# A token tower in 256-token chunks: the step loop written out, the score products of a chunk in one burst, keys and V spread by copies inside SBUF, one gather instead of two

### What does this kernel compute?

```python
out = base = emb_table[token_ids]                 # 64 x 128 tokens, 256 features
for d in range(8):                                # experts by the token's domain (-1: none)
    out = out + 0.1 * (base @ W_exp[d].T @ W_proj[d].T) * (domain_map[token_ids] == d)
h = out
x = layernorm(h)                                  # attention over the 64, batch of 128
q, k, v = heads(x @ Wq.T + bq), heads(x @ Wk.T + bk), heads(x @ Wv.T + bv)   # 16 heads of 16
q = q / (sqrt(16) * exp(beta))
# key t is seen from s if s >= t and (s - t) % 4 == 0: 4 groups of 16 positions per batch entry
h = h + merge(softmax(q @ k.T + bias) @ v) @ Wo.T + bo
x = layernorm(h)
logits = x @ Wg + bg                              # 8 gates
h = h + (x @ We + be) * softmax(logits)[best]
```

### What was edited?

The step loop is written out for all 32 chunks and its counters (`stand_alone`) are gone. The keys are spread into `k_slots` by eight copies from SBUF to SBUF per chunk and V into `v_diag` by sixteen, all issued by SyncE; the operands are zeroed once by GpSimd, VectorE's four multiplications and ScalarE's sixteen copies of a chunk go, and ScalarE saves V in one instruction. In `v_diag` the 17 values of a head now lie side by side. The scores of both tiles come in one burst, in which odd blocks take the other column group, so that eight places of the array are used; masking and what follows stand at the head of the next step. The domain is a 257th word of the embedding row, so one gather brings both, and all indices are loaded at once. The expert product moves to the PSUM bank of V, and the calls in the steps of all engines are put in another order.

```diff
-IDS_LAG, LAST_LAG = -2, 5
-LOOP_FROM, LOOP_TO = 10, 30
-
-
-def run_steps(engine, step):
-
-
-    def peeled(n):
+    def __init__(self, k):
+        self.k = k
+        self.par = k % 2
+        self.quad = k % 4
+        self.pair = k // 2
+
+
+LAST_LAG = 6
+
+
+def run_steps(step):
+
+    for n in range(-1, N_CHUNK + LAST_LAG):
         step(lambda lag: Chunk(n - lag) if 0 <= n - lag < N_CHUNK else None)
 
-    for n in range(LOOP_FROM):
-        peeled(n)
-    with engine.Fori(0, (LOOP_TO - LOOP_FROM) // 4) as j:
-        for s in range(4):
-            step(lambda lag: Chunk(LOOP_FROM + s - lag, j))
-    for n in range(LOOP_TO, N_CHUNK + LAST_LAG):
-        peeled(n)
+
+def group_of(quad, block):
+
+    return quad ^ (block % 2)
...
+        k_slots = pair("k_slots", [128, 4, HALVES, CHUNK])
+        v_sb = pair("v_sb", [128, 4, 2, 4, PER_HEAD])
+
+
+        v_diag = pair("v_diag", [128, BLOCKS, 4, 2, 4, PER_HEAD])
...
-        ps_dom, ps_expert = ps[:, 4, 0:CHUNK], halves(5)
-        ps_v = halves(6)
+        ps_dom, ps_expert = ps[:, 4, 0:CHUNK], halves(6)
+        ps_v = ps[:, 6, :].rearrange("p (u t e) -> p u t e", u=4, t=2)
...
+            def spread_k(c):
+                if c.k < 2:
+                    sp.wait_ge(s_cleared, 4 * c.k + 1)
+                sp.wait_ge(k_saved, c.k + 1)
+                wait_past(sp, scores_done, c.k - 1)
+                for m in range(8):
+                    rows_of = slice(D_HEAD * m, D_HEAD * (m + 1))
+                    sp.dma_start(k_slots[c.par][rows_of, m % 4, :, :], k_t[c.par][rows_of, :, :])\
+                      .then_inc(k_spread[c.par], 16)
+
+            def spread_v(c):
+                if c.k < 2:
+                    sp.wait_ge(s_cleared, 4 * c.k + 4)
+                sp.wait_ge(v_saved, c.k + 1)
+                wait_past(sp, ctx_done, c.k - 1)
+                for b in range(BLOCKS):
+                    for u in range(4):
+                        g = group_of(u, b)
+                        sp.dma_start(v_diag[c.par][32 * g:32 * g + 32, b, u, :, :, :],
+                                     v_sb[c.par][32 * b:32 * b + 32, u, :, :, :])\
+                          .then_inc(v_spread[c.par], 16)
...
             def gather(c):
-                pool.wait_ge(ids_in[c.par], 16 * c.pair + 16)
-
+                if is_first(c):
+                    pool.wait_ge(ids_in, 16)
                 wait_past(pool, h1_saved, c.k - 1)
                 wait_past(pool, dom_cast, c.k - 1)
-                stand_alone(pool, c)
                 for t in range(2):
-                    pool.indirect_dma_start(base[c.par][:, t, :], None, emb_table,
-                                            bass.IndirectOffsetOnAxis(id_sb[c.par][:, t:t + 1], 0))\
+                    at = 2 * c.k + t
+                    pool.indirect_dma_start(base[c.par][:, t, :].bitcast(INT32), None, rows,
+                                            bass.IndirectOffsetOnAxis(id_sb[:, at:at + 1], 0))\
                         .then_inc(base_in[c.par], 16)
-                for t in range(2):
-                    pool.indirect_dma_start(dom_int[c.par][:, t:t + 1], None, domain_map,
-                                            bass.IndirectOffsetOnAxis(id_sb[c.par][:, t:t + 1], 0))\
-                        .then_inc(dom_in[c.par], 16)
 
             def cast_domains(c):
-                pool.wait_ge(dom_in[c.par], 32 * c.pair + 32)
+                pool.wait_ge(base_in[c.par], 32 * c.pair + 32)
                 wait_past(pool, dom_spread, c.k - 1)
-                stand_alone(pool, c)
-                pool.tensor_copy(dom_bf[c.par][:, :], dom_int[c.par][:, :]).then_inc(dom_cast, 1)
+                pool.tensor_copy(dom_bf[c.par][:, :], base[c.par][:, :, DIM].bitcast(INT32)).then_inc(dom_cast, 1)
+
+            def clear_spreads(p):
+
+                pool.memset(k_slots[p][:, :, :, :], 0.0).then_inc(s_cleared, 1)
+                pool.memset(v_diag[p][:, :, :, :, :, :], 0.0).then_inc(s_cleared, 1)
+                pool.memset(v_sb[p][:, :, :, :, D_HEAD], 1.0).then_inc(s_cleared, 1)
+                pool.memset(v_sb[p][:, :, :, :, 0:D_HEAD], 0.0).then_inc(s_cleared, 1)
...
-            def save_v_diagonal(c):
-
+            def save_v(c):
                 act.wait_ge(v_done, c.k + 1)
-                wait_past(act, ctx_done, c.k - 1)
-                if isinstance(c.k, int) and c.k < 2:
-                    act.wait_ge(v_diag_cleared, 2 * c.k + 2)
-                for b in range(BLOCKS):
-                    for u in range(4):
-                        last = act.activation(v_diag[c.par][32 * u:32 * u + 32, :, b, u, 0:D_HEAD, :],
-                                              ps_v[32 * b:32 * b + 32, :, 64 * u:64 * u + 64]
-                                              .rearrange("p t (d i) -> p t d i", i=4), ACT.Copy)
-                last.then_inc(v_saved, 1)
-
-            def exponentials(c, t):
-                act.wait_ge(scores_shifted[t], c.k + 1)
-                wait_past(act, probs_turned[t], c.k)
-                act.activation(probs[t][:, :, :], shifted[t][:, :, :], ACT.Exp).then_inc(exp_done[t], 1)
+                if c.k < 2:
+                    act.wait_ge(s_cleared, 4 * c.k + 4)
+                wait_past(act, v_spread[c.par], 256 * c.pair)
+                act.activation(v_sb[c.par][:, :, :, :, 0:D_HEAD],
+                               ps_v[:, :, :, :].rearrange("p u t (i d) -> p u t i d", i=4), ACT.Copy)\
+                   .then_inc(v_saved, 1)
...
-            def clear_v_diagonal(p):
-
-                dve.memset(v_diag[p][:, :, :, :, :, :], 0.0).then_inc(v_diag_cleared, 1)
-                dve.wait_ge(v_diag_cleared, 2 * p + 1)
-                for u in range(4):
-                    last = dve.memset(v_diag[p][32 * u:32 * u + 32, :, :, u, D_HEAD, :], 1.0)
-                last.then_inc(v_diag_cleared, 1)
-
-            clear_v_diagonal(0)
...
-            def spread_k(c):
-                dve.wait_ge(k_saved, c.k + 1)
-                for t in range(2):
-                    wait_past(dve, scores_done[t], c.k - 1)
-                for i in range(4):
-                    last = dve.tensor_scalar(k_slots[c.par][:, :, i, :], k_t[c.par][:, :, :],
-                                             slot_mask[:, i:i + 1], None, ALU.mult)
-                last.then_inc(k_spread, 1)
...
@@ -805,7 +782,7 @@
                     pe.wait_ge(weights_lo, 1)
                 pe.wait_ge(base_lo_saved, c.k + 1)
                 wait_past(pe, expert_masked, c.k)
-                wait_past(pe, out_saved, 2 * c.k - 10)
+                wait_past(pe, v_saved, c.k - 1)
                 features_out(ps_expert, parts_of["w_exp"], base_hi[c.par], base_lo[c.par], expert_done)
...
-            def score_product(c, t):
+                pe.wait_ge(expert_masked, at_most_all(c.k + 2))
+                tokens_out(ps_v.rearrange("p u t e -> p t u e"), parts_of["wv"], xn1_hi[c.par], xn1_lo[c.par],
+                           v_done)
+
+            def score_product(c):
                 pe.wait_ge(q_saved, c.k + 1)
-                pe.wait_ge(k_spread, c.k + 1)
-                wait_past(pe, scores_masked[t], c.k)
-                if t == 0:
-                    pe.wait_ge(k_saved, c.k + 1)
-                else:
-                    pe.wait_ge(base_lo_saved, at_most_all(c.k + 3))
-                    wait_past(pe, h2_saved, c.k - 1)
-                stand_alone(pe, c)
-
-                for b in range(BLOCKS):
-                    cols = slice(t * TILE + b * BLOCK, t * TILE + (b + 1) * BLOCK)
-                    for u in range(4):
-                        rows = slice(64 * (u % 2), 64 * (u % 2) + 64)
-                        last = pe.matmul(ps_scores[t][32 * u:32 * u + 32, 4 * b:4 * b + 4, :],
-                                         q_t[c.par][rows, u // 2, cols],
-                                         k_slots[c.par][rows, u // 2, :, cols], start=True, stop=True)
-                last.then_inc(scores_done[t], 1)
+                pe.wait_ge(k_spread[c.par], 128 * c.pair + 128)
+                pe.wait_ge(k_saved, c.k + 1)
+                for j in range(2):
+                    wait_past(pe, scores_masked[j], c.k)
+                pe.wait_ge(base_lo_saved, at_most_all(c.k + 3))
+                wait_past(pe, h2_saved, c.k - 1)
+
+                for t in range(2):
+                    for e in range(2):
+                        for j in range(2):
+                            b = 2 * e + j
+                            cols = slice(t * TILE + b * BLOCK, t * TILE + (b + 1) * BLOCK)
+                            for u in range(4):
+                                rows = slice(64 * (u % 2), 64 * (u % 2) + 64)
+                                g = group_of(u, b)
+                                m = 4 * (2 * t + e)
+                                last = pe.matmul(ps_scores[j][32 * g:32 * g + 32, m:m + 4, :],
+                                                 q_t[c.par][rows, u // 2, cols],
```

(180 more changed lines are left out.)

81 lines of the change are left out of this document (14 added, 67 removed).

### Where does the old version spend its time?

How to read it: one execution, slowest core, us unless ns; L and a number is a source line. 1 busy time by engine, 2 the same in 40 slices (tenths; PEclk the granted TensorE clock), 3 DMA queues, 4 the chain that set the end, 5 groups by cost and what they waited for, 6 DMA issues and landing times.

```text
span 592.7 us, 20123 instructions
## 1 busy us (share of the span) xinstructions
PE 542.9 (92%) x7370; PEld 504.3 (85%) x7370; DVE 465.9 (79%) x1120; ACT 401.8 (68%) x1066; POOL 368.2 (62%) x552
## 2 busy tenths in 40 slices
PE   2579999999999988999799997999979999999973
PEld 2468999999999978999699997999979999999863
DVE  3668879888888886888878885789858889888873
ACT  3249787777877773777767785777747877777841
POOL 5467876667766773667756665666646676644330
PEclk9799999999999997999999998999989999999998
DMA  5000001110111011010111101011100111100011
GB/s 166 18 20 21 20 20 38 38 38 29 29 38 30 27 40 35 22 37 20 39 39 37 34 24 39 20 38 37 38 22 20 37 38 38 37 20 20 19 38 35
DMA packets 20989, 20.08 MB, mean 34 GB/s; under 512 B 8740, under 2 KB 18854, under 8 KB 20902
## 3 DMA queue, kind: packets, MB, share of 16 engines
q1 hardware_dynamic: 15782, 10.36, 5.7%
q0 software_dynamic: 5120, 8.43, 5.1%
HBM read 10.39 MB, written 8.39 MB: 32 GB/s over the span
## 4 chain that ended last, share of the span: by engine, by line
PE 74%; DVE 11%; issue 8%; ACT 4%; POOL 2%; DMA 1%; DVEq 1%; POOLq 0%; ACTq 0%
PE ps L774 27%; PE ps L763 20%; PE ps L861 10%; PE ps L880 10%; PE ps L752 7%; ACT v_diag L463 4%; DVE ln_raw L586 2%; DVE out_sb L685 2%; DVE ctx_lo L578 2%; DVE h L612 1%; POOL base L302 1%; DVE scores L636 1%; DMA dom_int<-domain_map,id_sb 1%; DVE ln_stat L591 0%; PE ps L798 0%
## 5 line engine op out<-in xcount | busy, mean ns | idle before, releaser
L463 ACT ACTIVATE v_diag<-ps 32x128 f32<-32x128 f32 x512 | 137.2, 268 | 5.6
L358 POOL TENSOR_TENSOR shifted<-scores,score_max 128x512 f32<-128x512 f32 x64 | 67.1, 1049 | 45.1 <-DVE score_max L642 43.7
L302 POOL DMA_INDIRECT base<-emb_table,id_sb x64 | 66.4, 1038 | 30.3 <-issue 27.7
L410 ACT ACTIVATE xn<-h,ln_shift,ln_rstd 128x256 f32<-128x256 f32 x128 | 69.8, 597 | 7.8 <-POOL ln_shift L333 4.8
L306 POOL DMA_INDIRECT dom_int<-domain_map,id_sb x64 | 60.7, 949 | 19.5 <-issue 19.5
L323 POOL TENSOR_TENSOR ln_var<-ln_stat,eps 128x2 f32<-128x2 f32 x64 | 13.2, 207 | 95.2 <-DVE ln_stat L591 94.3
L880 PE MATMUL ps<-v_diag,probs_t 128*32 128x68 f32 x2048 | 70.3, 304 | 0.0
L861 PE MATMUL ps<-k_slots,q_t 64*32 64x128 f32 x2048 | 69.0, 272 | 0.1
L880 PEld LDWEIGHTS ps<-v_diag,probs_t 128*32 128x32 f32 x2048 | 60.9, 126 | 4.7 <-issue 0.3
L861 PEld LDWEIGHTS ps<-k_slots,q_t 64*32 64x32 f32 x2048 | 51.9, 106 | 11.5 <-issue 7.3
L417 ACT ACTIVATE base_hi<-ps 128x512 fp32r<-128x512 f32 x32 | 19.2, 599 | 59.5 <-PE ps L752 59.5
(11 more groups left out here) (122 smaller groups left out, 1893.3 us busy)
## 6 DMA issues: line engine op xcount, KB each, us to landing
out<-out_sb SPq DMA_DIRECT2D x32, 256.0 KB, 2.2
base<-emb_table,id_sb POOLq DMA_INDIRECT x64
dom_int<-domain_map,id_sb POOLq DMA_INDIRECT x64, 2.3
id_sb<-ids SPq DMA_DIRECT2D x32, 1.0 KB, 1.8
w_exp_sb<-w_exp SPq DMA_DIRECT2D x1, 256.0 KB, 2.8
w_proj_sb<-w_proj SPq DMA_DIRECT2D x1, 256.0 KB, 3.0
wq_sb<-wq SPq DMA_DIRECT2D x1, 256.0 KB, 2.8
wk_sb<-wk SPq DMA_DIRECT2D x1, 256.0 KB, 3.3
```

The costliest lines, as they stand in the source:

```text
L302: pool.indirect_dma_start(base[c.par][:, t, :], None, emb_table, bass.IndirectOffsetOnAxis(id_sb[c.par][:, t:t + 1], 0))\
L358: pool.tensor_tensor(shifted[t][:, :, :], scores[t][:, :, :], score_max[t][:, :].unsqueeze(2).to_broadcast([128, 16, BLOCK]), ALU.subtract ...
L410: last = act.activation(dst[p][:, t, :], src[:, t, :], ACT.Identity, scale=L["rstd"][p][:, t:t + 1], bias=L["shift"][p][:, t:t + 1])
L463: last = act.activation(v_diag[c.par][32 * u:32 * u + 32, :, b, u, 0:D_HEAD, :], ps_v[32 * b:32 * b + 32, :, 64 * u:64 * u + 64] .rearrang ...
```

### What were the times without the change?

| | |
|---|---|
| time, median of 3 | 597.05 us (596.05 to 598.4) |
| span of the profiled execution | 592.7 us |
| TensorE busy / weight loads | 542.9 us (92%) / 504.3 us (85%) |
| VectorE, ScalarE, GpSimd busy | 465.9, 401.8, 368.2 us |
| DMA, share of 16 engines: hardware queue, gathers, instructions | 5.7%, 5.1%, 0.8% |
| TensorE on the chain that ended last | 74% of the span, "issue" 8% |

### Did it help?

Change in run time: +3.5%.

The changed kernel takes 617.6 us (median of 5, 614.5 to 618.4) against 596.1 us for the kernel before (median of 5 on the same chip): ratio 1.035, 95% interval 1.032 to 1.039. It is 3.5% slower.

The account below looks back on a forecast made before the run. The prediction took TensorE to bound the kernel: from 597 us it took 13.4 (loop turns), 8 (eight places) and 5 (joined bursts) and added 3 (clearing), giving 574 us, 8 times in 10 between 550 and 590.

Parts of the forecast that it names:

- TensorE bounds the kernel: Whole kernel: TensorE is busy 542.9 of 592.7 us, so relief of ScalarE and VectorE is worth almost nothing by itself.
- The loop's four turns: Step loop: TensorE stands at four turns for 13.4 us, which writing the loop out saves in full.
- The score burst would gain 8 us from eight places: Score bursts: 4 ns saved on each of 2048 matmuls, 8 us; probably weight loads keep the rate from halving.
- Joining the two bursts: Score bursts: one burst boundary less saves 0.15 us a chunk, 5 us.
- The side by side layout of V: Context burst: if strided reads of V held it back, the contiguous layout gives up to 30 us more.
- the sum: Whole kernel: 597 - 13.4 - 8 - 5 + 3 = 574 us.
- The head loses about 3 us to the clearing: Kernel head: GpSimd's clearing of the operands costs about 3 us.
- The strongest way to a slower end: SyncE's queue: 24 copies a chunk outlast the step, at 0.75 us each some 620 us; slower had 0.12.
- The rival that names it: SyncE's queue: its copies outlast the step and TensorE waits for operands, some 620 us; slower had 0.12.
- the threshold: SyncE's queue: above 16.6 / 24 = 0.69 us for each copy, TensorE waits for its operands.

### Why was the prediction wrong?

The main cause: SyncE's queue. The change makes SyncE issue 25 DMAs for each chunk of 256 tokens, on average 0.6 to 0.7 us to issue each whether it moves 17 or 34 KB, and the resulting 17.4 us per chunk are longer than TensorE's work for a chunk, 14.3 us after the change (16.6 us before). TensorE waits 64.8 us before the score bursts and 10.9 us before the context bursts. With the V copies merged so that the same bytes take 17 DMAs a chunk (half of them then land in the wrong rows), the kernel took 523.8 us instead of 617.6; with the keys alone put back on VectorE, 523.6 us; with all DMAs kept but half their bytes, 615.4 us. So it is their number, neither their bytes nor the landing. No run issued a part of the copies from another engine.

Point by point:

- TensorE bounds the kernel, so relief of the other engines is worth nothing by itself, and only TensorE's own time counts: this held for the kernel before, and was carried over to the changed one, where it fails. That VectorE's relief is worth nothing is shown once the queue is relieved: with the keys put back on it (54.1 us of its time) the kernel took 523.6 us, with merged V copies and no key work on it 523.8 us. For ScalarE no run shows it.
- The loop's four turns, 13.4 us, go away: consistent with the traces, whose chain shows none of them after; no run put the loop back, so its price was not isolated. It was counted too low: behind three of the four turns the granted clock stood at 0.50 or a mean of 0.63 for 4.5 to 5.5 us, and by the chain the four groups of matmuls there took 8.5, 7.3 and 7.3 us, against 5.7 us behind the fourth, where the clock stayed at 1.00. That is an estimated 6 us more.
- The score burst would gain 8 us from eight places, since something other than columns, probably weight loads, holds the rate of the context matmuls: wrong. Eight places against four were worth 20.8 us. The spacing of the context matmuls had been read rightly (34 ns with 68 columns instead of 128), but its cause was the 16-byte step in reading V and not a floor that would bind the scores too. Joining the two bursts was put at 5 us; from the kernel before to the joined burst on four places TensorE's busy time fell by 6.6 us (69.0 to 62.4), the layout of the keys and the order of calls with it.
- The side by side layout of V, "up to 30 us more", stood behind an "if" and outside the sum: it is real, 28.2 us with nothing else changed (552.0 against 523.8 us).
- The head loses about 3 us to the clearing: right by the trace. The first domain cast starts at 14.19 us instead of 10.78, the first expert product at 14.67 instead of 11.24.
- The strongest way to a slower end, that the copies take longer to issue than the step, with some 620 us as its time: this is what happened, at 617.6 us. It was given a chance of 0.12.

The step that failed: the sum had no term for SyncE's queue, on the ground that only TensorE's own time counts. That term measured 75.7 us of waits and some 14 us of slower matmuls. The rival that names it got 0.12, and there were two faults in that. The price of one issue was left open, although the trace of the kernel before has figures for it. Its SyncE queue, in the timeline:

```profile
9.16 0.47 SPq L274 DMA_DIRECT2D wo_sb<-wo  x1
9.67 0.47 SPq L275 DMA_DIRECT2D wf_sb<-we  x1
10.19 0.47 SPq L276 DMA_DIRECT2D wf_sb<-wg  x1
```

Loads of 256 KB (`wo`, `we`) and of 8 KB (`wg`), all over 128 partitions, take 0.47 us each and start 0.51 us apart: the price of an issue does not follow the bytes, and 25 at this price take 12.8 us. By itself that says that the queue fits; but it is a price at the head of the kernel, and the copies behind one another turned out at 0.59 us in the median and near 0.7 us on average, since one V copy in ten takes over 1 us. Even the output store went from 0.40 us in the kernel before, where it stands apart, to 0.58 us right behind the copies. The second fault is the threshold, 16.6 / 24 = 0.69 us, with the old step and without the output store. With the store and the 0.4 us a chunk that the forecast itself took from TensorE (8 + 5 us in 32 chunks) it is 16.2 / 25 = 0.65 us; with the 30 us that V's layout might give, 15.3 / 25 = 0.61 us; and with the 14.3 us that TensorE's step came to, known only afterwards, 0.57 us. These stand 12 to 27% above the 0.51 us on record, so 0.12 was too low a chance. The agreement of its 620 us with the measured time is partly luck: it took 18 us of queue against a step of 16.6 us, where 17.4 stood against 14.3, and left out the clock.

The sum itself, without the queue, would have been far too high as well: with the queue relieved the kernel takes 524 us, where 574 was forecast. Of these 50 us V's layout makes 28, the eight places 13 (20.8 where 8 was counted), the clock behind the loop's turns an estimated 6, and the rest is not assigned.

The queue's cost is also more than its waits. Between the changed kernel and the one with merged V copies the span differs by 612.7 - 522.8 = 89.9 us. About 73 us of it are waits before the two bursts (64.8 + 10.9 against 0.4 + 1.9), and 13.6 us are longer busy time of TensorE for the same work (490.3 against 476.7 us). The clock fits this: behind a wait of 2.88 us it stood at 0.50 for 3.3 us, and over the whole run its mean was 0.955 against 0.970.

### What carries over to other kernels?

Count the DMAs that one queue issues in a step, stores too, and multiply by the spacing of back-to-back issues in the trace at hand (0.5 us at the head, near 0.7 us on average in the loop here, for sizes from 8 to 256 KB); compare with the step that the bottleneck engine will have after the change, not with the old one. If it does not fit, make fewer and larger DMAs, or leave one of the parts on an engine that has time: the keys on VectorE gave 523.6 us. And where small matmuls on parts of the array come slower than their columns explain, look at the stride of the streamed operand before you call it a floor.

### What did the runs show of the hardware?

- A DMA issue on SyncE cost 0.59 us at the median (0.51 to 1.8) for SBUF to SBUF copies of 16 rows of 2 KB, 32 rows of 544 bytes and 32 rows of 1088 bytes. Weight loads of 256 KB at the head of the kernel before took 0.37 to 0.47 us, loads of 1 KB and less 0.23 to 0.44 us. In the stretches shown the runs of V copies took 0.69 to 0.73 us for each.
- The output store of 256 KB held SyncE's queue for 0.40 us in the kernel before, where it stands apart, and for 0.58 us right behind copies in the changed kernel.
- fp32 matmuls (32-column places, 68 streamed columns) were busy 70.4 us with streamed elements 16 bytes apart and 38.6 us with elements side by side.
- 64 recorded fp32 matmuls of 64 rows by 32 columns (two records for each matmul) took 1.88 us on four places and 1.08 us on eight, 29 and 17 ns for each record.
- Behind TensorE's wait of 2.88 us the granted clock was 1.00 for 1.1 us and then 0.60 to 0.61 in the mean for 4.3 us; behind the wait of 3.69 us it was 0.54 to 0.56 in the mean from the start of the burst, for 3.8 us; behind the wait of 1.56 us it stayed at 1.00. In the kernel before it fell behind loop turns of 3.52, 3.14 and 3.38 us and not behind one of 3.35 us.
